# The low parts of Q and K on VectorE instead of GpSimd, and K's rest part behind the third group's split

**Trace summary.** How to read it: one execution, slowest core, us unless ns; L and a number is a source line. 1 busy time by engine, 2 the same in 40 slices (tenths; PEclk the granted TensorE clock), 3 DMA queues, 4 the chain that set the end, 5 groups by cost and what they waited for, 6 DMA issues and landing times.

```text
span 608.2 us, 11974 instructions
## 1 busy us (share of the span) xinstructions
PE 525.6 (86%) x3680; PEld 296.4 (49%) x3680; DVE 440.8 (72%) x1174; ACT 290.1 (48%) x553; POOL 328.0 (54%) x534
## 2 busy tenths in 40 slices
PE   0636989798999899989998998999899988999682
PEld 0323435345554555456545644564466444377561
DVE  3497787679977997789779977897778884466121
ACT  0030565447545664566465547454655643632120
POOL 4600487448646764675576558425842522537673
PEclk9987989899999998999999999899999996899797
DMA  5034333103321332133213321322132372558880
GB/s 134 17 93 138 126 86 93 35 19 82 86 90 45 86 86 78 45 90 87 89 40 88 91 77 46 88 76 76 49 85 80 105 96 48 153 171 262 253 272 10
DMA packets 47900, 57.33 MB, mean 94 GB/s; under 512 B 8785, under 2 KB 38640, under 8 KB 47704
## 3 DMA queue, kind: packets, MB, share of 16 engines
q1 hardware_dynamic: 40238, 41.08, 25.6%
q0 software_dynamic: 6016, 14.05, 6.3%
q10 hardware_dynamic: 1584, 1.44, 0.8%
HBM read 18.76 MB, written 16.07 MB: 57 GB/s over the span
## 4 chain that ended last, share of the span: by engine, by line
PE 72%; DVE 13%; DMA 4%; issue 4%; ACT 2%; SPq 2%; POOL 1%; ACTq 1%; POOLq 0%; DVEq 0%
PE ps L1139 13%; PE ps L1120 12%; PE ps L1102 10%; PE ps L1045 10%; PE ps L1053 8%; PE ps L1376 4%; DVE negm L730 4%; PE ps L1036 4%; PE ps L1105 3%; PE ps L1082 2%; PE ps L1149 2%; DVE mparts L740 2%; DVE qk L723 1%; SPq L289 1%; PE ps L1363 1%
## 5 line engine op out<-in xcount | busy, mean ns | idle before, releaser
L730 DVE TENSOR_REDUCE negm<-ps 128x1 f32<-128x384 f32 (+3 forms) x352 | 218.8, 636 | 70.5 <-PE ps L1105 65.4
L561 ACT ACTIVATE probs<-ps 128x512 f32<-128x512 f32 (+1 forms) x352 | 191.8, 558 | 157.8 <-PE ps L1120 133.5
L433 POOL TENSOR_SCALAR_AFFINE_SELECT probs<-probs 128x128 f32<-128x128 f32 (+2 forms) x352 | 119.6, 346 | 217.5 <-ACT probs L561 215.2
L1102 PE MATMUL ps<-ks,qs 96*128 96x384 bf16 (+3 forms) x512 | 135.5, 310 | 3.0 <-DVE negm L730 2.9
L1120 PE MATMUL ps<-qs,ks 99*128 99x256 bf16 (+3 forms) x512 | 131.6, 310 | 1.6 <-ACT probs L561 1.4
L1139 PE MATMUL ps<-probs,vbuf 128*32 128x512 f32 (+3 forms) x1024 | 99.3, 461 | 0.7 <-POOL probs L433 0.7
L1105 PE MATMUL ps<-causal,idb 128*128 128x128 bf16 x384 | 83.3, 225 | 0.0
L1120 PEld LDWEIGHTS ps<-qs,ks 99*128 99x128 bf16 x512 | 47.7, 101 | 68.1 <-issue 30.2
L1045 PE MATMUL ps<-xnT,wqk 128*128 128x512 f32 x128 | 69.6, 636 | 3.0 <-DVE qk L723 2.3
L1102 PEld LDWEIGHTS ps<-ks,qs 96*128 96x128 bf16 x512 | 48.0, 99 | 43.5 <-DVE negm L730 18.1
L517 ACT ACTIVATE xnT<-ps 128x256 f32<-128x256 f32 (+1 forms) x56 | 24.8, 445 | 76.5 <-PE ps L1363 44.5
(11 more groups left out here) (105 smaller groups left out, 663.1 us busy)
## 6 DMA issues: line engine op xcount, KB each, us to landing
qs<-parts SPq DMA_DIRECT2D x186, 64.0 KB
ks<-parts SPq DMA_DIRECT2D x176, 64.0 KB
qs<-routed_rows SPq DMA_DIRECT2D x20, 258.0 KB, 3.1
ks<-routed_rows SPq DMA_DIRECT2D x20, 258.0 KB, 3.5
routed_rows<-pad SPq DMA_DIRECT2D x9, 258.0 KB, 6.8
we<-in_w_exp SPq DMA_DIRECT2D x1, 2048.0 KB, 9.3
ks<-parts ACTq DMA_DIRECT2D x16, 64.0 KB
wqk<-in_w_qk SPq DMA_DIRECT2D x1, 512.0 KB, 3.5
```

Source lines behind the costliest of these rows:

```text
L433: nc.gpsimd.affine_select(out=v, in_=v, compare_op=ALU.is_ge, fill=zero, base=0, pattern=[[0, U2[k][2]], [1, P]], channel_multiplier=-1).t ...
L561: nc.scalar.activation(probs[:, n % RING, 0:w], ps[:, S2B + n % 2, 0:w], ACT.Exp, scale=HEAD_DIM ** -0.5).then_inc(exped.sem, 1)
L730: nc.vector.tensor_reduce(negm[:, g % 2, h0:h0 + n, i], ps[:, S1B + at % 3, 0:n * (i + 1) * P].rearrange("p (h w) -> p h w", h=n), AX.X, A ...
L1102: mm = pe.matmul(ps[:, bank, x_ * w:(x_ + 1) * w], q[0:TROWS, hd, i * P:(i + 1) * P], kk[0:TROWS, hd, 0:w], start=i > 0, stop=i == 0 and x ...
```

**Starting point.**

| | us |
|---|---|
| median of three runs | 614.55 |
| the profiled execution, own time | 609.97 |
| its span in the profile | 608.2 |
| TensorE matmul busy | 525.6 (86%) |
| VectorE busy | 440.8 (72%) |
| ScalarE busy | 290.1 (48%) |
| GpSimd busy | 328.0 (54%) |
| share of the chain that ended last: TensorE / VectorE | 72% / 13% |
| of that, the first cast of the maxima's split, L740 | 2% |

**Computes.**

```python
h = one_hot(x) @ tok_weight                        # x: 8 sequences of 512 ids, width 256
h = h + attn(layernorm(h))                         # 16 heads of 16, rope, causal softmax
n = layernorm(h)
e = argmax(n @ gate_w.T)                           # 8 experts, one each token
h = h + n + expert_w[e] @ n

def attn(x):
    Q, K, V = split(x @ W_qkv.T)                   # S = 512
    Q, K = rope(Q), rope(K)
    p = softmax(where(causal, Q @ K.T / 4, -inf))
    return (p @ V) @ W_o.T
```

**Change tried.** GpSimd's `low_part` goes away. VectorE gets it, right behind the maxima of steps 15 (Q) and 19 (K). GpSimd's rest of K moves from step 16 to step 14 and first waits for `m_rdy`, the end of the third group's split. ScalarE's copy of that group's turned maxima, and TensorE's turn, move from step 16 to 17. Pieces of the front norm move from steps 21, 22, 23 to 22, 23, 29. The experts' identity is added in steps 29 and 31 instead of 34 and 37, in the first sequence alone.

```diff
 GpSimd
-            def low_part(f, t):
-                pool.wait_ge(middle.sem, middle.at(f, t + 1))
-                nc.gpsimd.tensor_tensor(parts[:, 2, t, :, :], qk[:, t, :, :], parts[:, 1, t, :, :],
-                                        ALU.subtract).then_inc(low.sem, 1)
...
-                        if t == 12:
-                            low_part(f, 0)
-                        if t == 16:
+                        if t == 14:
+                            pool.wait_ge(m_rdy.sem, m_rdy.at(s, 3))
                             rest(f, 1)
-                        if t == 19:
-                            low_part(f, 1)
-                    if first and t in (34, 37):
-                        add_identity(t // 37)
+                    if first and t in (29, 31):
+                        add_identity(t // 31)
 ScalarE
-                    if t in (6, 16, 27):
+                    if t in (6, 17, 27):
                         max_row(s, g + 1, misc((3, 8, 13)[g]))
 VectorE
+            def low_part(f, t):
+
+                dve.wait_ge(middle.sem, middle.at(f, t + 1))
+                nc.vector.tensor_tensor(parts[:, 2, t, :, :], qk[:, t, :, :], parts[:, 1, t, :, :],
+                                        ALU.subtract).then_inc(low.sem, 1)
...
-                        for piece in {16: (0,), 17: (1,), 18: (2, 3), 21: (4, 5), 22: (6, 7), 23: (8,),
+                        if t in (15, 19):
+                            low_part(f, t // 19)
+                        for piece in {16: (0,), 17: (1,), 18: (2, 3), 22: (4, 5), 23: (6, 7), 29: (8,),
                                       33: (9,), 34: (10,)}.get(t, ()):
                             if n.c < B:
                                 front_norm(n, piece)
 TensorE
-                    if t == 16:
+                    if t == 17:
                         if first:
                             pe.wait_ge(turned.sem, turned.at(f, 8))
...
                         turn_max(s, 2, misc(8))
```

More of the change, by code:

```diff
@@ L846, in start @@
                 for t in range(2):
-                    dve.wait_ge(middle.sem, middle.at(f, t + 1))
-                    nc.vector.tensor_tensor(parts[:, 2, t, :, :], qk[:, t, :, :], parts[:, 1, t, :, :],
-                                            ALU.subtract).then_inc(low.sem, 1)
+                    low_part(f, t)
                 dve.wait_ge(consts2.sem, 16 * N_CONST2)
```

**Outcome.** Change in run time: +0.64%.

| | before | after |
|---|---|---|
| median, us | 613.45 (20 runs, 608.96 to 619.39) | 616.51 (20 runs, 612.00 to 620.59) |
| ratio, 95% interval | | 1.0064 (1.0038 to 1.0091) |
| profiled span, us | 608.2 | 613.1 |
| VectorE busy, us | 440.8 | 454.9 |
| GpSimd busy, us | 328.0 | 310.7 |

The account below looks back on a forecast made before the run. TensorE was taken to set the pace where the change acts. A gain of 1.66 us less 0.6 us given back, in each of seven stages, made 7.4 us, or 607 us, range 601 to 613.

Parts of the forecast that it names:

- GpSimd's subtraction held the split's first cast: Third group's split on VectorE: its cast took 1.57 us, held by GpSimd's low part of Q; should fall to about 0.18.
- worth up to 1.66 us a stage: TensorE's wait for the split at the third group's turn vanishes: up to 1.66 us in seven stages, 11.6 us.
- VectorE takes on 2.44 us for 1.4 saved: In each stage VectorE gains two subtractions of 1.22 us, 2.44 us, and saves 1.4 us in the split's cast.
- three banks of lag: Pass 1's three banks let VectorE lag some two steps, hiding most added work; some 0.6 us a stage given back.
- The way to end slower: VectorE's subtraction of Q held by GpSimd's rest of K, about 1.5 us more; about 620 us; chance of slower 0.13.

**Why the prediction was wrong.**

The prediction was 607 us, from 614.55; measured were 616.51 us against 613.45, a ratio of 1.0064 (1.0038 to 1.0091).

**The main cause.** VectorE's new subtraction for Q starts 0.26 to 0.34 us after GpSimd's rest of K and is held until that ends: it takes 2.88 to 2.95 us in each of seven stages, where the same instruction takes 1.22 us undisturbed. With the rest of K held back until the subtraction is done, and nothing else altered, it takes 1.22 us each time, a stage falls from 60.26 to 58.61 us, and the kernel takes 603.98 us against 616.37 of the kernel before on the same chip, a ratio of 0.9803 (0.9735 to 0.9872). Seven times 1.65 us is 1.9% of the time, and the two ratios, 1.0064 and 0.9803, lie 2.6% apart: by this estimate the stages explain the larger part, and the rest is open.

**That GpSimd's subtraction held the split's first cast: right.** The cast takes 0.17 us where it took 1.57 in six of seven stages (in the first, the split's next instruction took 2.05 us in its place), and TensorE's waits for splits fell from 15.5 to 2.1 us.

**That this is worth up to 1.66 us a stage: mis-sized.** With that alone (low part of Q still on GpSimd, but behind the split), the third turn's wait fell to 0.15 us and the stage from 58.98 to 58.55 us only. GpSimd's rest of K came later, and TensorE met the wait again behind ScalarE. With the change GpSimd's low parts are gone, and the gain is larger: with the rest of K held back and VectorE's subtractions cut to 16 of 1,024 columns, so that neither the hold nor the moved work is left, a stage took 57.81 us, 1.17 less than before. With the low part of Q behind the split the whole time fell more than the stages at full clock say, 608.66 against 616.37 us; the last section has what can be said of that.

**That VectorE takes on 2.44 us for 1.4 saved: this step failed.** The sum left the hold out. VectorE takes on 2.88 + 1.22 = 4.10 us. From the maximum of step 14 to the end of the back norm it needed 26.43 us (25.60 busy), against 24.51 (23.15) before; TensorE's turn of the back norm, which had come 1.1 us after that end on its own account, now waited for it, and TensorE's wait for maxima rose from 2.9 to 8.2 us. With the two instructions kept apart the wait for maxima fell to 2.2 us, while that for the back norm stayed (5.4 us, 6.1 with the change). With the overlap but only 16 columns both are as before the change (2.2 and 2.9 us). So the wait for the back norm comes with the moved work, and that for maxima with the hold on top of it.

**That three banks of lag hide most of VectorE's work, some 0.6 us a stage given back: about right for the work, not for the work and the hold.** The cost of the moved work is a stage with the whole subtractions less one with 16 of their 1,024 columns. Without the overlap that is 58.61 - 57.81 = 0.80 us; with it, 60.26 - 58.26 = 2.00. Work without hold and hold without work each leave the kernel faster than before, 0.980 and 0.974 of its time. Together they are more than the lag can take: -1.17 of gain, 0.80 of work and 1.65 of hold on top of the work make the 1.28 us by which a stage became longer. Without the hold the gain would have been 0.37 us a stage, not the 1.06 (1.66 - 0.6) of the prediction.

**The way to end slower was named, and given too little weight.** It was this hold, "as the cast was", 1.5 us and 2.5 us net on VectorE; measured are 1.67 and 4.10 - 1.40 = 2.70, and TensorE did come to wait for maxima. Its 620 us counted 0.84 us (2.5 - 1.66) in each of seven stages, 5.9 us in all. A stage at full clock lengthened by more, 1.28 us, but the last interval and what follows it became 0.3 and 2.4 us shorter, and the median rose by 3.06 us: by luck its time is nearer than its terms. The evidence stood in the first paragraph of the prediction: an instruction of VectorE on SBUF operands had been seen to end together with GpSimd's subtraction, and the change starts another pair of the kind 0.3 us apart.

The Trainium skill's page SBUF — State Buffer, section SBUF: two separate sides, says that GpSimd and VectorE share one pair of ports, that a VectorE instruction with two SBUF inputs competes for it with a GpSimd instruction that reads SBUF, and that whichever starts first keeps it for its whole instruction. The traces agree: 16 columns, 0.17 us alone, took 1.84 us and ended 0.04 us after GpSimd's subtraction did.

**What to carry to other kernels.**

When work moves from GpSimd to VectorE, look up what GpSimd runs at the moment where it lands: an overlap with a 2.13 us instruction put 1.67 us on it in every stage, and one semaphore that kept the two apart made the change 2.6% faster by the two ratios (0.9803 against 1.0064 of before), and 1.2 to 1.3% between single runs of nearly the same mean granted clock (606.56 us at 0.954; 614.09 and 614.79 us at 0.955). The same hold of 1.67 us cost 0.45 us of a stage where VectorE had room, and 1.65 us where the moved work had filled it, so price holds and added work together, not each against the room alone.

**What the runs showed of the hardware.**

The hold goes both ways, and on VectorE it was as long for 16 columns as for 1,024 (1.84 - 0.17 and 2.89 - 1.22, 1.67 us each). Behind VectorE's subtraction a mask on GpSimd took up to 1.33 us, where the longest was 0.66 before; before the change four masks took 1.05 us after the low part of Q, and 2.04 us now. An instruction with one SBUF input can be held: the split's cast was, 1.57 us. VectorE's products, which read PSUM and one SBUF tensor, took 0.68 to 0.69 us throughout, and one of the kernel before took its 0.68 us while GpSimd subtracted from 134.37 to 136.51.

```profile
135.89 0.68 DVE L723 TENSOR_TENSOR turn<-ps,trig 128x512 f32<-128x512 f32 x1
```

Whether TensorE's short standstill bore on its clock is open. In the kernel before, in one of the stages, the granted clock fell to half, the 1.2 GHz level, soon after TensorE had waited for the held split; stretches of 1 us, with length, TensorE's busy time, granted clock, DMA share and GB/s:

```profile
379.00:380.00 1.00, 0.00 (x0) 1.00 0.07 22
...
381.00:382.00 1.00, 1.00 (x10) 0.96 0.34 97
382.00:383.00 1.00, 1.00 (x8) 0.50 0.50 128
...
385.00:386.00 1.00, 1.00 (x6) 0.83 0.40 99
```

That stage took 60.57 us, 1.59 more than the one ahead of it. But of the seven stages with such a wait the clock fell soon after it only in this one and in the first, whose wait was 2.55 us (a mean of 0.62 from 84 to 88 us). In the five others it stayed at full, and it also fell where TensorE had been busy throughout. One stretch of 4 us of each kind, of the kernel before: length, then TensorE, its weight loads, VectorE, ScalarE and GpSimd, granted clock, DMA share and GB/s:

```profile
230.00:234.00 4.00, 4.00 (x38) 1.73 (x38) 2.87 (x12) 1.25 (x3) 0.58 (x2) 0.72 0.17 48
...
442.00:446.00 4.00, 4.00 (x31) 2.77 (x24) 2.66 (x6) 2.52 (x4) 2.50 (x5) 1.00 0.31 83
```

On the chip of the experiments the mean granted clock of the kernel before was 0.936 to 0.951 over its runs, and 0.954 to 0.960 with the change and the overlap taken away. This may be where a part of the 12 us between their medians comes from, beyond what the stages at full clock give (0.37 us in each); it wasn't tested, as the other runs of the kernel before left no trace. Between the two single runs nearest in clock, 0.951 and 0.954, the difference is 611.38 - 606.56 = 4.8 us. With the low part of Q behind the split and nothing else altered, two runs at 0.946 took 610.75 and 610.73 us, where the kernel before took 615.95 us at that clock, 5.2 us more; seven stages of 0.43 us are 3.0 us, so a part of that difference lies neither in those stages nor in the mean clock, and stays open.
